# Two-layer graph kernel: the order of softmax weights and context rows where the two graphs meet

## The chip, the cores and the metric

The kernel runs on the 8 cores of one Trainium2 chip. The batch of 16 graphs is split over the cores, two graphs for each, and every core runs the same program on its own two graphs. The metric is the device time in microseconds of the slowest core. Engines are named as in the profile: PE is TensorE, with PEld its weight loads, DVE is VectorE, ACT is ScalarE, POOL is GpSimd, and SP is SyncE, which issues the transfers.

## What is computed

The input x is 16 x 512 x 384. Two residual blocks of a graph network follow one another, and the first has two layers. The change touches the second block only. The reference for it, cut to what matters (h is the normalised x, 512 x 384 for one graph):

```
u = einsum('bld,bmd->blm', h, h) / sqrt(384)
p = softmax(u, axis=-1)
delta = p * adjacency
attn = delta / (sum(delta, axis=2) + 1e-10)
h_left, h_self, h_right = h @ W.T + b, for three weights and biases
ctx = attn_above_diagonal @ h_left + diagonal(attn) * h_self + attn_below_diagonal @ h_right
o = relu(layer_norm(ctx) * gamma + beta)
x = x + o
```

## The kernel before

A graph has 512 rows, held as 4 blocks of 128 rows on the 128 partitions. The kernel counts stages: stages 0 to 3 are the two layers of the first block for the core's two graphs, stage 4 is the second block of the first graph, stage 5 that of the second graph. Each engine has one queue, and works through it in the order of the code. What the engines pass to one another goes by semaphores. The order of the work is that in which the calls stand in the code of each engine, written out by hand.

PSUM has eight banks. Four of them, `score0` to `score3`, hold the four 128 x 512 score blocks of a stage. The other four, `ring0` to `ring3`, go round over a list of jobs (`ring_jobs`): the values `hl`, `hr` and `hs` (the products with the left, right and self weights, four blocks each), the transposes `t`, and the context rows `c`. In the part that matters the jobs are hl 5, c 4, hr 5, hs 5, c 5, four blocks of each, so the bank of hr block b is that of c 4 block b, and the bank of hs block b is that of hr block b. A job may start when the job four before it has been read out (`wait_bank`).

All products are made in three matmuls (`mm3`, L676 to L678): each operand is a rounded high part and a low remainder, and high x high, high x low and low x high are summed. So every value that DVE, ACT or PE makes has to be split: ACT writes the high part, and DVE or POOL subtracts it for the low part. For the values of graph two `hr` this is `values_hi` on ACT (L473) and `values_lo` on DVE (L1208). For the weights it is `weight_hi_of` on ACT (L538, tile `d_hi`) and `weights_lo` on POOL (L375, tile `d_lo`). The low part of hr 5 goes to the tile that the profile names `ht_lo`, and hs 5 to `adjn`.

The softmax of stage s (4 or 5) goes so. DVE takes the row maximum of each score block (`maximum`, L1283) and negates it (`minus`, L1290). ACT makes a diagonal of the maxima (`max_diag`, L515) and the row sums of the exponentials (`sum_of_row`, L526). PE subtracts the maxima, now along the other axis, from the scores by one 512-column matmul for each block (`add_max`, L897). It waits there for `rows_summed`. ACT then takes the exponentials again (`exp_of`, L492, tile `td`). DVE multiplies by the adjacency and cuts out the diagonal (`weight_of`, L1261 to L1265: one 128 x 512 product and three 128 x 128 operations). ACT and POOL split the weight. `weight_hi_of(5, 0)` waits also for the last context block of stage 4, since `d_hi` is still read by it.

Context rows (`context`) take 15 matmuls for a block. DVE reads a finished block in `soft_row` (L1114, L1116, L995, L1122, L1000), which also gives the bank free. Then come the variance, an inverse root (`rsqrt`, L970 to L977), the scale and shift, and the residual sum. For graph two this is done block by block, mixed by hand: the string `TURNS` names which of several generators makes its next step. "n" is one block of the first graph's scaling (`norm_first_graph`, L1065), "0" to "3" is the next step of block 0 to 3 of the second graph, whose first step is `soft_row`. POOL adds the first graph's four scaled blocks to the residual (`add_rows`, L387) after ACT's relu (L663).

The calls that the change touches, as they stand before:

```
# TensorE
context(4, range(2)); add_max(5); context(4, range(2, NB)); values(5, "hr", 1); values(5, "hs", 2); context(5)
# ScalarE
for J in range(NB): values_hi(5, "hr", hr_hi[1], [J]); weight_hi_of(5, J)
# VectorE
for b in range(NB): finish(soft_row(4, b))
for J in range(NB): values_lo(5, "hr", hr_lo[1], hr_hi[1], [J]); weight_of(5, J)
```

Of the kernel before, what the change touches and what calls it, by code (L numbers as in the profile page):

```python
# [32 lines left out]
NB = S // P  # L33
# [8 lines left out]
RSQRT_GUESS, RSQRT_C1, RSQRT_C2 = float(0x5F08FD35), -2.04321474, 1.87620936  # L42


TURNS = "nnn0n00010010101020120121c313132132132323232c233232r3"

V_LIN, V_LN_A, V_LN_B, V_LEFT, V_RIGHT, V_SELF, V_GAMMA, V_BETA = 0, 2, 3, 4, 5, 6, 7, 8

# [39 lines left out]
def value_number(s, name, k):  # L88

    return 4 * s + k if s < 4 else 16 + 8 * (s - 4) + (4 if name == "hr" else 0) + k  # L90
# [16 lines left out]
def gnn_kernel(nc, x_in, adj_in, adjt_in, w_in, vec_in, lnab_in, out):  # L107
    with ExitStack() as ctx:
# [3 lines left out]
        def sem(name):  # L112
# [20 lines left out]
        hr_hi, hr_lo = ([r.rearrange("p (b v) -> p b v", b=NB) for r in pair]  # L133
                        for pair in ((mix[:, 0:NB * VW], htb[0][0][:, :]), (mix[:, NB * VW:2 * NB * VW], htb[0][1][:, :])))
# [105 lines left out]
        def job(name, s, k=0):  # L240

            return JOBS[name, s, k] + 1

        def bank(name, s, k=0):
            if (name, s) == ("t", 0):

                return score[k]
            return ring[JOBS[name, s, k] % 4]
# [7 lines left out]
        def weights_done(s, J):  # L256

            return count(s, J) - sum((s, J) > d for d in DVE_WEIGHTS)
# [183 lines left out]
        def _(act):  # L442
# [22 lines left out]
            def values_hi(s, name, hi, ks=range(NB)):  # L465
                for k in ks:
                    n = value_number(s, name, k)
                    if s < 4:
                        act.wait_ge(value_biased, n + 1)
                        act.activation(hi[:, k, 0:H], pt[:, n % 4, 0:H], ACT.Copy).then_inc(value_hi, 1)  # L470
                    else:
                        act.wait_ge(ring_full, job(name, s, k))
                        act.activation(hi[:, k, 0:H], bank(name, s, k)[:, 0:H], ACT.Copy).then_inc(value_hi, 1)  # L473
# [55 lines left out]
            def weight_hi_of(s, J):  # L529
                if (s, J) in DVE_WEIGHTS:  # L530
                    act.wait_ge(weight_done_dve, DVE_WEIGHTS.index((s, J)) + 1)
                else:
                    act.wait_ge(weight_done, weights_done(s, J))
                if s >= 4 and J == 0:

                    act.wait_ge(ring_full, job("c", s - 1, NB - 1))
                w = S if s < 4 else DW
                act.activation(d_hi[:, J, 0:w], td[:, J, 0:w], ACT.Copy).then_inc(weight_hi, 1)  # L538
# [18 lines left out]
            def self_values(s, bs=range(NB)):  # L557
                for b in bs:
                    act.wait_ge(ring_full, job("hs", s, b))
                    act.activation(hs[s % 2][:, b, :], bank("hs", s, b)[:, 0:H], ACT.Copy).then_inc(self_copied, 1)  # L560
# [93 lines left out]
            max_diag(5)  # L654
            for J in range(NB):
                exp_of(5, J)
            for J in range(NB):
                values_hi(5, "hr", hr_hi[1], [J])
                weight_hi_of(5, J)
            self_values(5)  # L660
            for b in range(NB):
                act.wait_ge(normed, b + 1)
# [11 lines left out]
        def _(pe):  # L674
# [110 lines left out]
            def context(q, bs=range(NB)):  # L785

                x = q % 2

                pe.wait_ge(*value_low(q, "hl", NB - 1))
                if q >= 4:  # L790
                    pe.wait_ge(*value_low(q, "hr", NB - 1))
                    pe.wait_ge(ones_done, 2 * (q - 3))
                for b in bs:
                    wait_bank("c", q, b)
                    cols = slice(b * P, (b + 1) * P)
                    terms = []
                    for J in range(NB):
                        if q < 4 or J > b:
                            terms.append((J, cols, hl_hi[x], hl_lo[x]))
                        elif J == b:  # L800
                            terms.append((J, cols, hl_hi[x], hl_lo[x]))
                            terms.append((J, slice(S, DW), hr_hi[x], hr_lo[x]))
                        else:
                            terms.append((J, cols, hr_hi[x], hr_lo[x]))
                    for n, (J, c, vh, vl) in enumerate(terms):
                        if b == 0:
                            pe.wait_ge(*weight_split(q, J))
                        m = mm3(bank("c", q, b)[:, 0:VW], (d_hi[:, J, c], d_lo[:, J, c]),
                                (vh[:, J, :], vl[:, J, :]), n == 0, n == len(terms) - 1)
                    m.then_inc(ring_full, 1)  # L810
# [121 lines left out]
            add_max(4)  # L932
            values_outer(5, "hl", 0, [2])
            soft_scores(5)
            context(4, range(2))
            add_max(5)
            context(4, range(2, NB))
            values(5, "hr", 1)
            values(5, "hs", 2)
            context(5)  # L940
# [3 lines left out]
        def _(dve):  # L944
# [18 lines left out]
            def finish(chain_of_steps):  # L963
                for _ in chain_of_steps:
                    pass
# [130 lines left out]
            def soft_sums(q):  # L1096

                dve.wait_ge(rows_summed, count(q - 4, NB - 1))

                dve.wait_ge(weight_done, weights_done(q, NB - 1))  # L1100
                return mark(dve.scalar_tensor_tensor(zc, exp_total, 1e-10, diag[:, q % 2, :], ALU.mult, ALU.add))
# [102 lines left out]
            def values_lo(s, name, lo, hi, ks=range(NB)):  # L1204

                for k in ks:
                    dve.wait_ge(value_hi, value_number(s, name, k) + 1)
                    dve.tensor_tensor(lo[:, k, 0:H], bank(name, s, k)[:, 0:H], hi[:, k, 0:H].bitcast(F32),  # L1208
                                      ALU.subtract).then_inc(value_lo_dve, 1)
# [45 lines left out]
            def weight_of(s, J):  # L1255

                x = s % 2
                t = td[:, J, :]
                lo, hi = J * P, (J + 1) * P
                dve.wait_ge(exp_done, count(s, J))  # L1260
                link(dve.tensor_tensor(t[:, 0:S], t[:, 0:S], adjt[x][:, J, :], ALU.mult))  # L1261
                dve.scalar_tensor_tensor(unread[:, :], t[:, lo:hi], 1.0, ident[:, :], ALU.mult, ALU.mult,  # L1262
                                         accum_out=diag[:, x, J:J + 1])
                dve.tensor_tensor(t[:, S:DW], t[:, lo:hi], above[:, :], ALU.mult)
                dve.tensor_tensor(t[:, lo:hi], t[:, lo:hi], below[:, :], ALU.mult).then_inc(weight_done, 1)  # L1265
# [128 lines left out]
                maximum(5, J)  # L1394
            minus(5, NB - 1)
            dve.wait_ge(dve_chain, first_sums)
            for b in range(NB):
                finish(soft_row(4, b))
            for J in range(NB):
                values_lo(5, "hr", hr_lo[1], hr_hi[1], [J])  # L1400
                weight_of(5, J)
            last_sums = soft_sums(5)
            scaling = soft_scale()
            for b in range(NB):
# [5 lines left out]
                     "n": norm_first_graph(), "c": centre_last(), "r": add_shared_block(1)}  # L1410
            for turn in TURNS:
                next(turns[turn], None)
# [31 lines left out]
```

## Time and profile before

| | |
|---|---|
| median of 3 runs | 291.08 us (290.76 to 291.2) |
| the profiled execution, its own time | 291.37 us |
| its span, slowest core (core 0) | 289.5 us |
| spans of the other cores | 284.9 to 289.0 us |
| busy on core 0 | PE 256.6 us, DVE 181.2, ACT 115.2, POOL 108.7 |
| granted clock of PE, mean of core 0 | 0.955 |

The span runs from a core's first instruction to its last, and the profiled execution's own time is 1.87 us longer than it. Times in rows count from the start of the span. "Idle before" is the time an engine did nothing ahead of a row, with what it then was released by. The granted clock is 1.00 at 2.4 GHz and 0.50 at 1.2 GHz.

### The profile page before, as it was taken

To read this page: it belongs to the slowest core of one execution; us is meant where nothing else is said; L and a number is where in the kernel's file an instruction comes from. 1 tells how busy PE (TensorE), PEld (TensorE's weight loads), DVE (VectorE), ACT (ScalarE), POOL (GpSimd) and SP (SyncE) were. 2 spreads that over 40 slices of the span, in tenths; PEclk is the share of its full clock that TensorE was granted. 3 is DMA by queue.
4 is the path that set the end of the run, shared out by engine and by line. 5 is a ranking of instruction groups with operands and counts; after the bars stand their busy time and mean duration, and the time that the engine had idled before them with its cause. 6 is when DMAs were issued, how large, how long until landed. Compare 5 with 4: busy or idle time off the path is not lost.

```text
span 289.5 us, 4768 instructions; the slowest of 8 cores (284.9 to 289.5 us)
## 1 busy us (share of the span) xinstructions
PE 256.6 (89%) x1398; PEld 237.4 (82%) x1398; DVE 181.2 (63%) x517; ACT 115.2 (40%) x211; POOL 108.7 (38%) x93
## 2 busy tenths in 40 slices
PE   5489999999999999999998979999999869977900
PEld 5378899889998899998987969999989859967900
DVE  2723564253755334675587978568865893659996
ACT  0453244434375421574334037333467462233220
POOL 2172058533089400295033819503050600233642
PEclk9959999999999999999999989999999997999965
DMA  6994005237101100000003110000000000000023
GB/s 142 304 303 143 0 0 182 57 94 164 44 3 13 69 0 3 0 0 3 0 0 85 37 45 2 1 0 2 0 2 2 0 0 2 0 1 2 13 97 109
DMA packets 8520, 13.93 MB, mean 48 GB/s; under 512 B 688, under 2 KB 6960, under 8 KB 8496
## 3 DMA queue, kind: packets, MB, share of 16 engines
q1 hardware_dynamic: 8496, 13.64, 16.3%
q8 instruction: 12, 0.20, 0.3%
q14 instruction: 12, 0.10, 0.1%
HBM read 12.06 MB, written 1.57 MB: 47 GB/s over the span
## 4 chain that ended last, share of the span: by engine, by line
PE 65%; DVE 16%; issue 9%; DMA 3%; ACT 3%; POOL 2%; DVEq 1%; SPq 1%; ACTq 0%; POOLq 0%
PE ring L676 11%; PE ring L678 11%; PE ring L677 11%; PE score L677 5%; PE score L676 5%; PE score L678 5%; PE ring L732 3%; PE ring L733 3%; PE ring L736 3%; DMA w_stage<-in_w 3%; DVE td L1261 2%; PE ring L825 2%; DVE unread L1262 1%; DVE xres L1071 1%; DVE td L1265 1%
## 5 line engine op out<-in xcount | busy, mean ns | idle before, releaser
L375 POOL TENSOR_TENSOR d_lo<-td,d_hi 128x512 fp32r<-128x512 f32 (+1 forms) x21 | 29.4, 1420 | 41.7 <-ACT d_hi L538 41.7
L381 POOL TENSOR_TENSOR td<-td,adjt 128x512 f32<-128x512 f32 x13 | 17.0, 1320 | 63.7 <-ACT td L487 63.7
L676 PE MATMUL ring<-w_hi,ht_hi 128*128 128x384 f32 x108 | 36.4, 337 | 0.0
L678 PE MATMUL ring<-w_hi,ht_lo 128*128 128x384 f32 x108 | 36.4, 337 | 0.0
L677 PE MATMUL ring<-w_lo,ht_hi 128*128 128x384 f32 x108 | 36.2, 335 | 0.0
L1201 DVE TENSOR_TENSOR mix<-ring,mix 128x512 fp32r<-128x512 f32 x24 | 15.8, 688 | 31.4 <-ACT mix L463 31.4
L676 PE MATMUL score<-ht_hi,mix 128*128 128x256 f32 (+2 forms) x96 | 31.9, 333 | 1.3 <-DVE mix L1201 1.3
L676 PE MATMUL ring<-hl_hi,d_hi 128*128 128x386 f32 x84 | 29.0, 346 | 3.2 <-ACT adjn L560 1.3
L677 PE MATMUL score<-ht_lo,mix 128*128 128x256 f32 (+2 forms) x96 | 31.6, 329 | 0.0
L678 PE MATMUL score<-ht_hi,mix 128*128 128x256 f32 (+2 forms) x96 | 31.4, 327 | 0.0
L362 POOL TENSOR_TENSOR w_lo<-w_stage,w_hi 128x1152 fp32r<-128x1152 f32 x7 | 19.2, 2743 | 31.0 <-ACT w_hi L449 31.0
L678 PE MATMUL ring<-hl_hi,d_lo 128*128 128x386 f32 x84 | 28.7, 342 | 0.0
L677 PE MATMUL ring<-hl_lo,d_hi 128*128 128x386 f32 x84 | 28.7, 341 | 0.0
L538 ACT ACTIVATE d_hi<-td 128x512 fp32r<-128x512 f32 (+1 forms) x24 | 15.7, 667 | 22.8 <-DVE td L1265 14.1
L463 ACT ACTIVATE mix<-ring 128x512 fp32r<-128x512 f32 x24 | 13.5, 599 | 23.7 <-PE ring L678 13.8
L676 PEld LDWEIGHTS score<-ht_hi,mix 128*128 128x128 f32 x96 | 18.5, 192 | 2.9 <-issue 1.6
L678 PEld LDWEIGHTS ring<-w_hi,ht_lo 128*128 128x128 f32 x108 | 20.3, 188 | 0.0
L676 PEld LDWEIGHTS ring<-w_hi,ht_hi 128*128 128x128 f32 x108 | 20.3, 188 | 0.0
L677 PEld LDWEIGHTS ring<-w_lo,ht_hi 128*128 128x128 f32 x108 | 20.3, 188 | 0.0
L676 PEld LDWEIGHTS ring<-hl_hi,d_hi 128*128 128x128 f32 x84 | 16.0, 191 | 4.2 <-issue 4.1
L677 PEld LDWEIGHTS score<-ht_lo,mix 128*128 128x128 f32 x96 | 18.4, 191 | 1.2
L678 PEld LDWEIGHTS score<-ht_hi,mix 128*128 128x128 f32 x96 | 18.3, 191 | 1.2
(169 smaller groups left out, 617.6 us busy)
## 6 DMA issues: line engine op xcount, KB each, us to landing
w_stage<-in_w SPq DMA_DIRECT2D x7, 576.0 KB, 4.2
adjt<-in_adjt SPq DMA_DIRECT2D x2, 1024.0 KB, 8.1
xres<-in_x SPq DMA_DIRECT2D x8, 192.0 KB, 6.5
vec<-in_vec SPq DMA_DIRECT2D x1, 960.0 KB, 7.9
vec<-in_vec SPq DMA_DIRECT2D x1, 768.0 KB, 10.7
out<-xres SPq DMA_DIRECT2D x1, 768.0 KB, 3.5
out<-xres SPq DMA_DIRECT2D x4, 192.0 KB, 2.1
adjt<-in_w SPq DMA_DIRECT2D x1, 576.0 KB, 9.4
```

Source lines behind the costliest of these rows:

```text
L362: pool.tensor_tensor(w_lo[:, n % 3, :, :], stage_of(n), w_hi[:, n % 3, :, :].bitcast(F32), ALU.subtract).then_inc(w_lo_done, 1)
L375: pool.tensor_tensor(d_lo[:, J, 0:w], td[:, J, 0:w], d_hi[:, J, 0:w].bitcast(F32), ALU.subtract).then_inc(weight_lo, 1)
L381: pool.tensor_tensor(td[:, J, 0:S], td[:, J, 0:S], adjt[s % 2][:, J, :], ALU.mult).then_inc(weight_done, 1)
L463: act.activation(hi[:, k, :], bank(name, s, k)[:, :], ACT.Copy).then_inc(mixed_hi, 1)
L538: act.activation(d_hi[:, J, 0:w], td[:, J, 0:w], ACT.Copy).then_inc(weight_hi, 1)
L676: pe.matmul(dst, a[0], b[0], start=start, stop=False)
L677: pe.matmul(dst, a[0], b[1], start=False, stop=False)
L678: return pe.matmul(dst, a[1], b[0], start=False, stop=stop)
L732: pe.matmul(bank(name, s, c)[:, :], w[0], high, start=k == 0, stop=False)
L733: pe.matmul(bank(name, s, c)[:, :], w[1], high, start=False, stop=False)
L736: m = pe.matmul(bank(name, s, c)[:, :], weight(slot, k, c * P, (c + 1) * P)[0], feat(s, k, 0, S)[1], start=False, stop=k == NC - 1)
L1201: dve.tensor_tensor(lo[:, k, :], bank(name, s, k)[:, :], hi[:, k, :].bitcast(F32), ALU.subtract).then_inc(mixed_lo, 1)
```

## The change

The first graph's four context blocks and the second graph's four weights were done one after the other on DVE. Now two weights stand between and behind the context rows, and the low parts of the hr values come two places later than they did. On ACT the high part of weight J stands ahead of the values of block J-1. On PE the second graph's maxima are subtracted behind three of the first graph's context blocks, not behind two. In `TURNS` one "0" goes behind the fourth "n". From ACT's last lines on, and so for all of PE and DVE, line numbers of the changed kernel are 2 higher.

```
-TURNS = "nnn0n00010010101020120121c313132132132323232c233232r3"
+TURNS = "nnnn000010010101020120121c313132132132323232c233232r3"
...
@@ scalar @@
-            for J in range(NB):
-                values_hi(5, "hr", hr_hi[1], [J])
+            weight_hi_of(5, 0)
+            for J in range(1, NB):
                 weight_hi_of(5, J)
+                values_hi(5, "hr", hr_hi[1], [J - 1])
+            values_hi(5, "hr", hr_hi[1], [NB - 1])
...
@@ tensor @@
-            context(4, range(2))
+            context(4, range(NB - 1))
             add_max(5)
-            context(4, range(2, NB))
+            context(4, [NB - 1])
...
@@ vector @@
-            for b in range(NB):
+            for b in range(NB - 1):
                 finish(soft_row(4, b))
-            for J in range(NB):
-                values_lo(5, "hr", hr_lo[1], hr_hi[1], [J])
+            weight_of(5, 0)
+            finish(soft_row(4, NB - 1))
+            weight_of(5, 1)
+            for J in range(2, NB):
+                values_lo(5, "hr", hr_lo[1], hr_hi[1], [J - 2])
                 weight_of(5, J)
+            values_lo(5, "hr", hr_lo[1], hr_hi[1], [2, 3])
```

On DVE, from the last instruction of the first graph's third context block on, the queue before was this (the rows with xhat, stats and moments are `soft_row`, those with td and unread `weight_of`, those with ht_lo `values_lo`):

```order
L1000 BN_AGGR moments<-stats 128x2 [waits dve_chain]
L1114 SCALAR_TENSOR_TENSOR xhat<-adjn,small,ring 128x384 [waits dve_chain,self_copied,ring_full]
L1116 TENSOR_TENSOR small<-small,ring 128x1
L995 BN_STATS stats<-xhat 128x6 [waits dve_chain]
L1122 SCALAR_TENSOR_TENSOR small<-small 128x1 [waits soft_read]
L1000 BN_AGGR moments<-stats 128x2 [waits dve_chain]
L1208 TENSOR_TENSOR ht_lo<-ring,ht_hi 128x384 [waits dve_chain,value_hi]
L1261 TENSOR_TENSOR td<-td,adjt 128x512 [waits exp_done]
L1262 SCALAR_TENSOR_TENSOR unread,small<-td,ident 128x128 [waits dve_chain]
L1264 TENSOR_TENSOR td<-td,above 128x128
L1265 TENSOR_TENSOR td<-td,below 128x128
L1208 TENSOR_TENSOR ht_lo<-ring,ht_hi 128x384 [waits value_hi]
```

and now, from the last instruction of weight 0 on, which follows the third context block, it is this:

```order
L1267 TENSOR_TENSOR td<-td,below 128x128
L1116 SCALAR_TENSOR_TENSOR xhat<-adjn,small,ring 128x384 [waits self_copied,ring_full]
L1118 TENSOR_TENSOR small<-small,ring 128x1
L997 BN_STATS stats<-xhat 128x6 [waits dve_chain]
L1124 SCALAR_TENSOR_TENSOR small<-small 128x1 [waits soft_read]
L1002 BN_AGGR moments<-stats 128x2 [waits dve_chain]
L1263 TENSOR_TENSOR td<-td,adjt 128x512 [waits dve_chain,exp_done]
L1264 SCALAR_TENSOR_TENSOR unread,small<-td,ident 128x128 [waits dve_chain]
L1266 TENSOR_TENSOR td<-td,above 128x128
L1267 TENSOR_TENSOR td<-td,below 128x128
L1210 TENSOR_TENSOR ht_lo<-ring,ht_hi 128x384 [waits value_hi]
L1263 TENSOR_TENSOR td<-td,adjt 128x512 [waits exp_done]
```

The third `soft_row` is followed by a whole weight, then come the fourth `soft_row` and another weight, and the first low part of the hr values stands behind both.

On ACT, behind the four exponentials of stage 5 (L492), the order before was values (ht_hi), weight (d_hi), in turn:

```order
L492 ACTIVATE td<-score 128x512 [waits max_added,weight_lo_dve]
L473 ACTIVATE ht_hi<-ring 128x384 [waits ring_full]
L538 ACTIVATE d_hi<-td 128x640 [waits weight_done,ring_full]
L473 ACTIVATE ht_hi<-ring 128x384 [waits ring_full]
L538 ACTIVATE d_hi<-td 128x640 [waits weight_done]
L473 ACTIVATE ht_hi<-ring 128x384 [waits ring_full]
L538 ACTIVATE d_hi<-td 128x640 [waits weight_done]
L473 ACTIVATE ht_hi<-ring 128x384 [waits ring_full]
L538 ACTIVATE d_hi<-td 128x640 [waits weight_done]
L560 ACTIVATE adjn<-ring 128x384 [waits ring_full] x4
```

and now it is, from the same exponential on:

```order
L492 ACTIVATE td<-score 128x512 [waits max_added,weight_lo_dve]
L538 ACTIVATE d_hi<-td 128x640 [waits weight_done,ring_full]
L538 ACTIVATE d_hi<-td 128x640 [waits weight_done]
L473 ACTIVATE ht_hi<-ring 128x384 [waits ring_full]
L538 ACTIVATE d_hi<-td 128x640 [waits weight_done]
L473 ACTIVATE ht_hi<-ring 128x384 [waits ring_full]
L538 ACTIVATE d_hi<-td 128x640 [waits weight_done]
L473 ACTIVATE ht_hi<-ring 128x384 [waits ring_full] x2
L560 ACTIVATE adjn<-ring 128x384 [waits ring_full] x4
```

Two weights go first, and two values stand together at the end, ahead of the self values (adjn).

On PE the four subtractions of the maxima stood behind the 30th matmul of context 4 (the last three of its block 1 here, then the first of block 2):

```order
L676 MATMUL ring<-hl_hi,d_hi 128x386
L677 MATMUL ring<-hl_lo,d_hi 128x386
L678 MATMUL ring<-hl_hi,d_lo 128x386
L897 MATMUL score<-maxdiag,minus_r 128x512 [waits diag_ready,rows_summed]
L897 MATMUL score<-maxdiag,minus_r 128x512 [waits rows_summed] x3
L676 MATMUL ring<-mix,d_hi 128x386 [waits value_lo_dve,value_lo,ones_done]
```

and stand now behind the 45th, with block 3 after them:

```order
L678 MATMUL ring<-hl_hi,d_hi 128x386
L679 MATMUL ring<-hl_lo,d_hi 128x386
L680 MATMUL ring<-hl_hi,d_lo 128x386
L899 MATMUL score<-maxdiag,minus_r 128x512 [waits diag_ready,rows_summed]
L899 MATMUL score<-maxdiag,minus_r 128x512 [waits rows_summed] x3
L678 MATMUL ring<-mix,d_hi 128x386 [waits value_lo_dve,value_lo,ones_done]
```

No instruction is added or removed on any engine; POOL's and SP's queues are as they were.

## Rows read from the trace of the kernel before

**Rows 1.** The page's first part: busy time, share of the span, instructions.

```profile
PE 256.6 (89%) x1398; PEld 237.4 (82%) x1398; DVE 181.2 (63%) x517; ACT 115.2 (40%) x211; POOL 108.7 (38%) x93
```

**Rows 2.** Timeline of PE: start us, us, engine, line, operation, idle before; maxima and context 4.

```profile
219.00 1.07 PE L897 MATMUL score<-maxdiag,minus_r 128*128 128x512 f32 x4
...
237.47 1.02 PE L897 MATMUL score<-maxdiag,minus_r 128*128 128x512 f32 x3 [1.34 <-ACT maxdiag L515]
...
239.14 0.51 PE L676 MATMUL ring<-mix,d_hi 128*128 128x386 f32 x1
...
242.87 0.34 PE L676 MATMUL ring<-hl_hi,d_hi 128*128 128x386 f32 x1
```

**Rows 3.** Timeline of DVE, same columns: context rows of the first graph.

```profile
236.48 0.61 DVE L1114 SCALAR_TENSOR_TENSOR xhat<-adjn,small,ring 128x384 f32<-128x384 f32 x1
...
238.29 0.61 DVE L1114 SCALAR_TENSOR_TENSOR xhat<-adjn,small,ring 128x384 f32<-128x384 f32 x1 [0.25 <-DVE moments L1000]
...
243.69 0.61 DVE L1114 SCALAR_TENSOR_TENSOR xhat<-adjn,small,ring 128x384 f32<-128x384 f32 x1 [3.84 <-PE ring L678]
```

**Rows 4.** Timeline of DVE: values and weights of the second graph.

```profile
249.12 0.68 DVE L1261 TENSOR_TENSOR td<-td,adjt 128x512 f32<-128x512 f32 x1
...
252.46 1.30 DVE L1261 TENSOR_TENSOR td<-td,adjt 128x512 f32<-128x512 f32 x1
...
259.99 0.56 DVE L1208 TENSOR_TENSOR ht_lo<-ring,ht_hi 128x384 fp32r<-128x384 f32 x1 [1.31 <-ACT ht_hi L473]
```

**Rows 5.** Timeline of ACT, same columns.

```profile
219.54 2.07 ACT L492 ACTIVATE td<-score 128x512 f32<-128x512 f32 x4 [0.37 <-PE score L897]
...
238.44 2.06 ACT L492 ACTIVATE td<-score 128x512 f32<-128x512 f32 x4
...
250.76 0.74 ACT L538 ACTIVATE d_hi<-td 128x640 fp32r<-128x640 f32 x1 [2.22 <-DVE td L1265]
```

**Rows 6.** Timeline of POOL, same columns.

```profile
251.65 1.57 POOL L375 TENSOR_TENSOR d_lo<-td,d_hi 128x640 fp32r<-128x640 f32 x1 [20.99 <-ACT d_hi L538]
...
269.34 4.42 POOL L387 TENSOR_TENSOR xres<-xhat,xres 128x384 f32<-128x384 f32 x4 [3.86 <-ACT xhat L663]
```

**Rows 7.** Timeline of PE: values of the second graph and context 5.

```profile
246.04 0.33 PE L750 MATMUL ring<-bias_rows,minus_r 128*128 128x384 f32 x1
...
260.70 0.41 PE L750 MATMUL ring<-bias_rows,minus_r 128*128 128x384 f32 x1 [1.91 <-DVE ht_lo L1208]
...
264.01 0.41 PE L676 MATMUL ring<-hl_hi,d_hi 128*128 128x386 f32 x1 [1.33 <-ACT adjn L560]
...
274.48 0.33 PE L678 MATMUL ring<-ht_hi,d_lo 128*128 128x386 f32 x1
```

**Rows 8.** Timeline of DVE: from the last weight to the end.

```profile
262.65 0.16 DVE L1101 SCALAR_TENSOR_TENSOR small<-small 128x4 f32<-128x4 f32 x1
...
263.94 1.56 DVE L971 TENSOR_TENSOR small<-small 128x4 f32<-128x4 f32 x1
...
267.96 1.68 DVE L1065 SCALAR_TENSOR_TENSOR xhat<-xhat,small,vec 128x384 f32<-128x384 f32 x3 [0.18 <-DVE small L977]
269.55 0.60 DVE L1114 SCALAR_TENSOR_TENSOR adjt<-adjn,small,ring 128x384 f32<-128x384 f32 x1
...
271.32 0.51 DVE L1122 SCALAR_TENSOR_TENSOR small<-small 128x1 f32<-128x1 f32 x1
...
277.51 0.61 DVE L1114 SCALAR_TENSOR_TENSOR adjt<-adjn,small,ring 128x384 f32<-128x384 f32 x1
...
285.62 1.49 DVE L1071 SCALAR_TENSOR_TENSOR xres<-adjt,xres 128x384 f32<-128x384 f32 x3
```

**Rows 9.** Windows, core 0: busy us of PE, PEld, DVE, ACT, POOL, PEclk, DMA share, GB/s.

```profile
239.00:243.00 4.00, 4.00 (x14) 3.90 (x14) 0.80 (x3) 1.50 (x4) 0.00 (x0) 0.57 0.01 4
256.00:264.00 8.00, 4.69 (x25) 3.81 (x24) 6.28 (x18) 2.47 (x5) 3.34 (x3) 1.00 0.00 0
```

**Rows 10.** Windows, core 4, same columns.

```profile
257.00:264.00 7.00, 6.08 (x21) 5.60 (x20) 6.18 (x21) 2.26 (x5) 1.93 (x1) 0.53 0.00 0
```

## The prediction

> **What bounds the kernel now.** I read the page's busy shares first: PE is busy for 89% of the span, DVE for 63% [rows 1]. Then I followed the chain of waits from the last instruction back, and it does not run on PE at the end. From the softmax sums of the second graph (DVE at 262.65) to the last residual row (285.62 + 1.49 = 287.11) DVE runs with hardly a gap [rows 8], while PE has made its last matmul at 274.48 [rows 7]. So the last 24.5 us are DVE's own work, with one condition: context block b of the second graph must be there when DVE wants it. What starts this stretch is the loop before it. DVE waits there for ACT 1.31 to 1.37 us each time round, ACT waits for DVE's weight, and POOL's `d_lo` holds up DVE's product: the 512-column product (L1261) takes 0.68 us at 249.12, and 1.30 us at 252.46, where POOL is at work from 251.65 to 253.22 [rows 4, 6]. It ends 0.54 us after POOL does. The loop goes round four times, a turn in about 4 us, though DVE's own part of a turn is only half of it.
>
> Two things keep the loop from starting. It waits for the hr values, which PE begins at 246.04 [rows 7]. And PE is late with these since it stands idle for 1.34 us ahead of the maxima (until 237.47), after which its clock falls: the 12 matmuls from 239.14 to 242.87 come 0.31 us apart, against 0.177 later (60 from 264.01 to 274.48) [rows 2, 7], and the granted clock is 0.57 from 239 to 243 [rows 9]; the two levels are 1.2 GHz (0.50) and 2.4 GHz (1.00). Meanwhile DVE idles for 3.84 us ahead of the third context block, at 243.69 [rows 3].
>
> **The change, part by part.** Nothing is added or removed, so the sum is made of start times. I take core 0, the slowest, and its clock from the profile.
>
> PE. Blocks 0 and 1 of context 4 end their issue at 235.96 (237.47 less 1.34, less 0.17 for the last matmul's end beyond the next one's start) [rows 2]. Block 2 now follows at once: 15 matmuls at 0.177 = 2.66, so 238.62. The maxima need the row sums of ACT, whose last ends where the exponentials begin, at 238.44 to 238.55 [rows 5]: met by under 0.1 us, so I cost the wait at nothing, and at 0.2 us if it misses. Four of them take 0.90 us (as from 219.00) [rows 2]: 239.52. Block 3 ends at 242.18, and hr starts there and not at 246.04: **3.9 us earlier** on PE.
>
> ACT. Its first exponential started 0.54 us after the first subtraction (219.00, 219.54), and four take 2.07 us [rows 2, 5]. So they end at 241.2, not 240.5, with DVE wanting the first at 241.9. Nothing is lost.
>
> DVE. A `soft_row` has a pitch of 1.81 us (236.48 to 238.29) [rows 3]. The third starts at 240.1, since its block is there at 238.9, and weight 0 at 241.9. Its high part starts on ACT 1.64 us after the product (249.12, 250.76), and POOL 0.89 us later (251.65) [rows 4, 5, 6]. So POOL works on low part 0 from 244.45 to 246.02. The fourth `soft_row` starts at 243.4, beside it. Its large operation reads PSUM, and the value remainders (L1208), which do too, took 0.56 us wherever they stood. But its small product L1122 has both operands in SBUF, and behind POOL's work in the tail such a one took 0.51 us at 271.32 [rows 8]. Here it comes at about 244.6 (an estimate: two of its three steps lie ahead of it, so two thirds of the pitch of rows 3), and must wait for POOL's end at 246.0. One third of the pitch less the product's own length is left behind it, some 0.3 us. If POOL did not hold it, the end of this step would come 0.4 us sooner; if POOL held the large operation too, some 0.5 us later. So the fourth `soft_row` is done at 246.3, and weight 1's product runs free behind it, at its short length: it ends at 246.95. Before, that product ended at 252.46 + 1.30 = 253.76 [rows 4]. From here the pattern is the old one (ACT high part, ACT values, DVE low values, DVE product behind POOL), **shifted by 6.8 us**: the last weight is done at 255.8 where it was at 262.6. One half turn is new: behind weight 3 the last two value blocks still have to go through ACT and DVE, 1.31 us of waiting and 2 x 0.47 us [rows 4]. So the sums start at 258.0 and not at 262.65 [rows 8]: **4.6 us earlier**.
>
> PE again, where the price is. hs block b takes the bank of hr block b and so waits for that block's low part. These come at 249.8, 253.7, 257.5 and 258.0 (low part 1 is what was 259.99, less 6.8, plus 0.47). PE has hr ready at 249.2. So it will **stand idle some 0.8 us ahead of hs block 0 and 2.1 us ahead of each of hs blocks 1 and 2**, where before it had one hole of 1.91 us [rows 7]. hs 2 starts at 257.75 (0.24 us after the low part, as at 260.70 after 259.99 + 0.47), two blocks take 3.75 us (20 matmuls at 0.177, and 0.2 us for the first behind a wait), and context 5 starts at 261.5, not 264.01: **2.5 us earlier**. Its 60 matmuls take 10.8 us (264.01 to 274.81) [rows 7], so block 3 is there at 272.3.
>
> The tail on DVE. From the sums to the first scaled block took 5.31 us (262.65 to 267.96), of which 1.4 us was one small product held up behind POOL (1.56 at 263.94, against 0.15 for its like) [rows 8]. Now POOL's last low part ends at 258.35, and the sums wait 0.35 us for it instead. So scaling starts at 258.0 + 0.35 + 3.9 = 262.3. The fourth "n" now comes ahead of block 0. It is issued at 263.9, while POOL's first residual sum (1.38 us after scaling starts, 269.34 against 267.96; 4.42 / 4 = 1.1 us) holds it until 264.8 [rows 6, 8]. So `soft_row` of block 0 starts at 265.3, not 269.55. The rest took 17.56 us (269.55 to 287.11), less 0.6 us for the fourth "n", which stood inside it (a third of 1.68). That gives 282.3: **4.8 us earlier**, if PE keeps its clock. Block 3 was wanted 7.96 us after block 0 (277.51); less 0.6 that is 272.7 now, and it is ready at 272.3, so PE has 0.4 us to spare, no more.
>
> The clock. Core 0 fell to 1.2 GHz behind its hole of 1.34 us [rows 2, 9], which the change closes. Core 4 shows what the other place can do: behind its hole of the hs stage it was at a granted clock of 0.53 for 7 us, with the same order of work [rows 10]. Core 0 had one hole of 1.91 us and one of 1.33 there and kept 1.00 [rows 9]. Now there are two of above 2 us within 6 us, and the slowest of eight cores decides. I take one stretch like that of rows 2: 12 matmuls cost 3.73 - 2.12 = 1.6 us more. Less the 0.4 us to spare, the end moves by 1.2 to 1.3 us. At the low end none, at the high end 7 us as on core 4, which is 3.2 us and would leave a gain of 2.0.
>
> **Sum:** -4.8 + 1.3 = -3.5 us against the profiled execution's 291.37, so 287.9. The median of the runs is 0.29 us lower, which gives **287.6**.
>
> The Trainium skill (Perfetto Trace Analysis, Optimization Strategies) says that in general the matmul engine is to be kept as highly used as possible, and that one should work on what blocks it. That speaks against this change, which opens wider holes on PE. By that rule the gain would be the 2.5 us by which context 5 starts earlier, and by the trace of DVE it is 4.8; it is the upper end of rival B. The trace sides with DVE: PE is done 12 us before the end [rows 7, 8].
>
> **The rivals.**
> A. *PE keeps its clock* and DVE's chain alone decides. For it: core 0 kept 1.00 through the hs stage [rows 9]. Against: the holes are larger now. -4.8 us: 286.3.
> B. *PE becomes the bound of the tail*, by two low stretches or by 7 us of one. DVE then waits for context blocks. For it: 0.4 us to spare, core 4's 7 us [rows 10]. Gain 1.9 to 2.5, so 288.9.
> C. *Slower than before.* Place: PE from hs block 2 on. If the holes drop the clock and it does not come back, each matmul costs 0.14 us more, and 20 of hs and 60 of context 5 give 11.4 us: 291.08 - 4.8 - 0.4 + 11.4 = 297.3. It turns into a loss from (4.8 + 0.4) / 0.14 = 37 such matmuls. Against it: matmuls without a hole brought the clock back within 4 us at 242.87, and core 4 had 21 in its low stretch.
> D. *The change doesn't do what it says.* If the maxima still waited, or POOL blocked DVE's `soft_row` and the following weight by turns of 1.5 us, DVE's chain would start from the same hr values as before and all that is left is within 0.5 us. Against: every start above has more than 0.1 us of room but one.
>
> **How the numbers follow.** One low stretch, gain 2.6 to 4.4: chance 0.50. A: 0.25. B: 0.18. C: 0.04. D: 0.03. The three runs spread over 0.44 us; 0.2% (0.6 us) is about what can be told from no change. Faster by more: 0.50 + 0.25 + 0.18 = 0.93. The same: D, 0.03. Slower: 0.04. The range leaves out C, D and the upper part of B, and below it takes in A with 0.5 us for a hold by POOL that may fall away: 285.7 to 289.3.
>
> **What would show it.** In the profile after: no idle time ahead of the maxima, and hr starting on PE near 242. No DVE wait of 3.8 us ahead of the third context block. The sums at about 258.0. Two waits of PE for `ht_lo`, each above 2 us. Context 5 starting between 261.5 and 263. PE's granted clock below 1 somewhere from 253 to 265 on the slowest core, and full if A holds. The forecast is wrong if the span shortens by less than 2.5 us while the sums start 4.6 us earlier (then the tail gave it back), or if the sums don't start earlier (then the loop was not what held DVE).

## The result, and the profile after

The changed kernel takes 286.96 us (median of 4 runs, 286.83 to 287.39) against 291.14 for the kernel before on the same chip: the ratio is 0.9862, with a 95% interval of 0.9845 to 0.9879, so 4.0 us less (3.5 to 4.5). The forecast was 287.6, in a range of 285.7 to 289.3. In a slower state of the chip the cores of one die are granted a lower clock: three of all the executions fell into it (307.8 us in e1 and in e3, 309.9 us in the kernel before), and the ratios leave them out. The spans of the eight cores, which were 284.9 to 289.5 us, are 281.5 to 285.2, and the slowest is now core 3:

```profile
core 0: 283.3 us, clock 0.974
...
core 3: 285.2 us, clock 0.968
```

PE's waits behind 225 us on core 3, the slowest (engine, line, waited for: us in total, times, longest). The wait ahead of the maxima (1.34 us in [rows 2]) is no longer in the list, and the values' line L752 now has two long waits:

```profile
PE ring L752 <- DVE ht_lo L1210: 3.4, 2, 1.9
PE ring L678 <- DVE d_lo L1276: 1.1, 1, 1.1
PE ring L678 <- POOL d_lo L375: 0.7, 1, 0.7
```

PE's timeline on core 3 has the four maxima at once, the first hr value at 243.33, and the two holes ahead of hs 1 and hs 2 that the prediction spoke of, of 1.49 and 1.88 us:

```profile
239.74 1.09 PE L899 MATMUL score<-maxdiag,minus_r 128*128 128x512 f32 x4
...
243.33 0.33 PE L752 MATMUL ring<-bias_rows,minus_r 128*128 128x384 f32 x1
...
253.75 0.41 PE L752 MATMUL ring<-bias_rows,minus_r 128*128 128x384 f32 x1 [1.49 <-DVE ht_lo L1210]
...
257.62 0.41 PE L752 MATMUL ring<-bias_rows,minus_r 128*128 128x384 f32 x1 [1.88 <-DVE ht_lo L1210]
```

DVE's timeline on core 3 is to be held against [rows 3, 4, 8]. The third context row waits 0.60 us and not 3.84. The small product L1124 takes 1.26 us beside POOL's first low part, which the second view shows from 244.47 to 246.04. The sums (L1103) start at 257.85, where they were at 262.65, the scaled blocks at 261.88, the second graph's first context row at 264.77 and its last at 272.40:

```profile
236.04 0.61 DVE L1116 SCALAR_TENSOR_TENSOR xhat<-adjn,small,ring 128x384 f32<-128x384 f32 x1
...
240.02 0.62 DVE L1116 SCALAR_TENSOR_TENSOR xhat<-adjn,small,ring 128x384 f32<-128x384 f32 x1 [0.60 <-PE ring L680]
...
244.80 1.26 DVE L1124 SCALAR_TENSOR_TENSOR small<-small 128x1 f32<-128x1 f32 x1
...
257.85 0.28 DVE L1103 SCALAR_TENSOR_TENSOR small<-small 128x4 f32<-128x4 f32 x1
...
261.88 2.96 DVE L1067 SCALAR_TENSOR_TENSOR xhat<-xhat,small,vec 128x384 f32<-128x384 f32 x4 [0.18 <-DVE small L979]
264.77 0.60 DVE L1116 SCALAR_TENSOR_TENSOR adjt<-adjn,small,ring 128x384 f32<-128x384 f32 x1
...
272.40 0.61 DVE L1116 SCALAR_TENSOR_TENSOR adjt<-adjn,small,ring 128x384 f32<-128x384 f32 x1
...
275.29 1.00 DVE L1136 SCALAR_TENSOR_TENSOR small<-moments,small 128x1 f32<-128x1 f32 x1
```

POOL on the same core, its first low part and its last residual sum:

```profile
244.47 1.57 POOL L375 TENSOR_TENSOR d_lo<-td,d_hi 128x640 fp32r<-128x640 f32 x1 [14.25 <-ACT d_hi L538]
...
275.29 0.99 POOL L387 TENSOR_TENSOR xres<-adjt,xres 128x384 f32<-128x384 f32 x1 [0.76 <-ACT adjt L672]
```

In the windows of core 3 (busy us of PE, PEld, DVE, ACT, POOL, then PEclk) the clock falls once, from 232 to 236.5, behind the two holes that stand ahead of all this in both kernels, and is at 1.00 through the hs stage:

```profile
232.00:236.50 4.50, 4.22 (x15) 4.25 (x16) 4.36 (x15) 2.44 (x8) 0.00 (x0) 0.62 0.00 0
236.50:250.00 13.50, 13.50 (x78) 13.33 (x77) 9.81 (x32) 5.54 (x12) 2.76 (x2) 1.00 0.01 1
250.00:262.00 12.00, 8.63 (x48) 8.05 (x48) 8.56 (x29) 4.36 (x9) 3.46 (x3) 1.00 0.00 1
```

**All cores side by side.** A core's own start shifts by more than 3 us from run to run, so I count from the start of the first graph's first context row on DVE (236.48 on core 0 before, 236.04 on core 3 after). The granted clock in the windows 228 to 240 and 240 to 250 tells three kinds of cores apart: no fall, an early fall (near 232, ahead of the maxima), a late one (near 239, behind the wait for them). Every cell is from the DVE timelines of the profiled executions, in us behind that start; cores of a kind agree within 0.15 us. The hs stage, near 257, can have a fall of its own. Before, it had one on cores 4 and 7, of 7 us [rows 10] and about half that, and these end at 49.12 and 49.10, like core 6 without any (49.11). In the changed kernel no core has it.

| kernel, kind of core | third context row | sums | first row of graph two | last row | last residual ends |
|---|---|---|---|---|---|
| before, no or early fall | 5.67 | 24.66 | 31.56 | 39.51 | 49.11 |
| before, late fall (cores 0, 2, 3) | 7.21 | 26.19 | 33.09 | 41.05 | 50.65 |
| changed, no fall (0, 1, 4, 7) | 3.63 | 21.25 | 28.17 | 35.80 | 45.40 |
| changed, early fall (2, 3, 5, 6) | 3.98 | 21.81 | 28.72 | 36.36 | 45.96 |
| e1, maxima moved only, no fall | 3.63 | 22.35 | 29.25 | 37.21 | 46.81 |
| e1, early fall | 3.98 | 23.91 | 30.82 | 38.77 | 48.38 |
| e2, interleaving only, late fall (0, 2 to 6) | 7.21 | 24.86 | 31.78 | 39.41 | 49.80 |
| e2, early fall and one in the hs stage (1, 7) | 5.69 | 23.33 | 31.15 | 39.06 | 49.29 |
| e5, pointer scalars, no fall | 3.62 | 20.86 | 27.77 | 35.03 | 43.42 |
| e6, values first, no fall | 3.63 | 18.38 | 26.53 | 34.16 | 43.76 |
| e7, both, no fall | 3.62 | 17.47 | 25.64 | 32.55 | 40.98 |

Some cores have 0.78 us more behind their last row (10.38 in place of 9.60 us): core 1 before, core 3 in the changed kernel and in e1, cores 0 and 7 in e8, and in e2 the six with the late fall (the other two have 10.23). On core 3 of the changed kernel DVE's variance L1136 and POOL's residual sum start within 0.01 us of each other (275.29 in both views above), and DVE loses: 1.00 us for an operation of 0.16. On core 5 they start as close (275.19 and 275.18), and the operation takes 0.16. The cells above leave this hold out, but for e2, where all cores have it.

### The profile page after: what moved, and what is told of

The parts are those of the page before. It is cut to its first block, busy times and chain, and to the rows that moved or that the text cites. A ratio compares the mean times of both kernels' runs of the same rounds, so it can differ in the third digit from the quotient of the medians.

```text
span 285.2 us, 4768 instructions; the slowest of 8 cores (281.5 to 285.2 us)
## 1 busy us (share of the span) xinstructions
PE 254.7 (89%) x1398; PEld 236.2 (83%) x1398; DVE 182.0 (64%) x517; ACT 115.2 (40%) x211; POOL 108.1 (38%) x93
## 3 DMA queue, kind: packets, MB, share of 16 engines
HBM read 12.06 MB, written 1.57 MB: 48 GB/s over the span
## 4 chain that ended last, share of the span: by engine, by line
PE 69%; DVE 12%; issue 8%; ACT 5%; DMA 3%; POOL 2%; DVEq 1%; SPq 1%; ACTq 0%; POOLq 0%
PE ring L678 13%; PE ring L680 13%; PE ring L679 13%; PE score L679 5%; PE score L678 5%; PE score L680 5%; PE ring L734 3%; PE ring L735 3%; PE ring L738 3%; DMA w_stage<-in_w 3%; PE ring L827 2%; ACT ht_hi L456 1%; DVE xres L1073 1%; DVE td L1263 1%; PE ring L752 1%
## 5 line engine op out<-in xcount | busy, mean ns | idle before, releaser
L678 PE MATMUL score<-ht_hi,mix 128*128 128x256 f32 (+2 forms) x96 | 31.4, 327 | 1.3 <-DVE mix L1203 1.3
L680 PE MATMUL score<-ht_hi,mix 128*128 128x256 f32 (+2 forms) x96 | 30.9, 322 | 0.0
L538 ACT ACTIVATE d_hi<-td 128x512 fp32r<-128x512 f32 (+1 forms) x24 | 15.7, 667 | 23.2 <-DVE td L1267 12.5
L678 PEld LDWEIGHTS score<-ht_hi,mix 128*128 128x128 f32 x96 | 18.1, 188 | 3.0 <-issue 1.8
L680 PEld LDWEIGHTS score<-ht_hi,mix 128*128 128x128 f32 x96 | 18.1, 188 | 1.1
```

The costliest lines, as they stand in the source:

```text
L678: pe.matmul(dst, a[0], b[0], start=start, stop=False)
L680: return pe.matmul(dst, a[1], b[0], start=False, stop=stop)
```

## The experiments

All start from the changed kernel but e1, which starts from the kernel before. Times are medians; the ratios are against the kernel before on the same chip, with 95% intervals. The kernel before took 291.14 us beside the changed kernel, 290.46 beside e1, e2, e3 and e5, and 290.95 beside e4 and e6 to e8. So medians of different groups compare only to within some 0.7 us, and the ratios and the rows above are the surer measure.

**e1: only TensorE's order.**

```
 (kernel before, tensor)
-            context(4, range(2))
+            context(4, range(NB - 1))
             add_max(5)
-            context(4, range(2, NB))
+            context(4, [NB - 1])
```

> The kernel before with only TensorE's order changed: the second graph's maxima are subtracted behind three context blocks. Theory 1 (what holds the loop is the late start of the hr values on TensorE): hr starts 3.9 us earlier, the loop of values and weights keeps its old order and starts 3.9 us earlier with it, no idle time ahead of the maxima, so 287.2 us, and the rest of the change is worth under 0.5 us. Theory 2 (what counts is that VectorE's waits in the loop are filled by context rows): the loop takes as long as before and TensorE only waits elsewhere, gain under 1 us, so above 290.

Measured: ratio 0.9958 (0.9943 to 0.9972), 1.2 us less and not 3.9. Neither number of theory 1 nor its claim that the rest is worth under 0.5 us held: the whole change is worth 4.0. The trace says why. Core 0's DVE timeline, its first context row and its low part of hr 0 (L1208):

```profile
235.87 0.61 DVE L1114 SCALAR_TENSOR_TENSOR xhat<-adjn,small,ring 128x384 f32<-128x384 f32 x1
...
244.21 0.56 DVE L1208 TENSOR_TENSOR ht_lo<-ring,ht_hi 128x384 fp32r<-128x384 f32 x1 [0.76 <-ACT ht_hi L473]
```

And the same two on core 3:

```profile
236.42 0.61 DVE L1114 SCALAR_TENSOR_TENSOR xhat<-adjn,small,ring 128x384 f32<-128x384 f32 x1
...
246.32 0.56 DVE L1208 TENSOR_TENSOR ht_lo<-ring,ht_hi 128x384 fp32r<-128x384 f32 x1 [0.76 <-ACT ht_hi L473]
```

Core 0 has no fall of the clock, and its first low part starts 8.34 us behind its first context row; on core 3, with the early fall, it is 9.90. The low part waits for PE in a straight line, so each microsecond that PE loses shows. Before, the early fall was free (4, 5 and 7 end like core 6, which had none), since PE then waited for ScalarE's row sums in any case. So e1 is worth 49.11 - 46.81 = 2.3 us on a core without a fall, but 0.7 us on one with the early fall, and the slowest of eight is one of these. My 3.9 was the difference from a late fall: it holds for cores like core 0 alone (26.19 to 22.35 at the sums).

**e2: all but TensorE's order.**

```
 (changed kernel, tensor)
-            context(4, range(NB - 1))
+            context(4, range(2))
             add_max(5)
-            context(4, [NB - 1])
+            context(4, range(2, NB))
```

> The changed kernel with TensorE's old order: the maxima stand behind two context blocks again, VectorE, ScalarE and the turns stay as changed. Theory 1: the third context block comes to VectorE at about 243.7 again, weight 1 ends 3.2 us earlier than before but the new half turn at the end of the loop takes 2.25 us back, so a gain of about 1.2 us, 289.9. Theory 2: most of the 4.2 us, below 288.5.

Measured: ratio 0.9973 (0.9961 to 0.9986), 0.8 us less. That is theory 1's side. The rows say more than the time. The sums come 1.33 us earlier than before on cores of the same kind (24.86 against 26.19, 23.33 against 24.66), which is theory 1's 1.2 us, and on the cores with the late fall the last row comes 1.64 us earlier. But all eight cores then meet POOL's residual sum, so that the end comes only 0.85 us earlier. On core 0, DVE and then POOL:

```profile
277.16 0.98 DVE L1136 SCALAR_TENSOR_TENSOR small<-moments,small 128x1 f32<-128x1 f32 x1
```

```profile
277.14 0.99 POOL L387 TENSOR_TENSOR xres<-adjt,xres 128x384 f32<-128x384 f32 x1 [0.76 <-ACT adjt L672]
```

So the two parts give 1.2 and 0.8 us apart and 4.0 together, and the rows show where the rest was. On cores where the falls cost nothing the parts nearly add: at the sums the maxima's place gives 2.31 us (24.66 to 22.35) and the interleaving 1.33, and the two together give 3.41. What each part lacks by itself is the way past the falls. Without the new order on PE the late fall stays (on six of eight cores in e2, on none in e1 and in the changed kernel). Without the interleaving the early one costs 1.56 us at the sums (e1), with it 0.56.

**e3: the old string of turns.**

```
-TURNS = "nnnn0000...
+TURNS = "nnn0n000...
```

> The changed kernel with the old string of turns: the first step of the second graph's block 0 stands ahead of the fourth scaled block. The context block is there 0.6 us after the third scaled block is done, so VectorE waits 0.6 us and then scales the fourth block inside the chain of block 0. Expected within 0.4 us of the changed kernel, 286.6 to 287.4. If the order matters, it is because VectorE's fourth scaling meets GpSimd's sums: then 287.9 or more.

Measured: 287.17 us, ratio 0.9872 (0.985 to 0.9894), the same as the changed kernel within the noise. On cores without a fall the last residual ends at 45.41 against 45.40: the turn alone is worth nothing. But e3 showed by chance what the forecast had built on. On cores 2 and 4 the clock fell in the hs stage. Core 2, two windows (columns as above):

```profile
254.00:258.00 4.00, 2.10 (x12) 1.81 (x11) 2.69 (x9) 2.26 (x5) 1.54 (x1) 0.96 0.00 0
258.00:262.00 4.00, 4.00 (x16) 4.00 (x15) 3.39 (x13) 0.76 (x2) 0.00 (x0) 0.61 0.00 0
```

DVE's timeline on the same core, the scaled blocks and the first context row of graph two:

```profile
260.62 1.68 DVE L1067 SCALAR_TENSOR_TENSOR xhat<-xhat,small,vec 128x384 f32<-128x384 f32 x3 [0.18 <-DVE small L979]
264.40 0.61 DVE L1116 SCALAR_TENSOR_TENSOR adjt<-adjn,small,ring 128x384 f32<-128x384 f32 x1 [2.11 <-PE ring L680]
```

DVE waits 2.11 us for PE ahead of block 0, where it waits 0.54 on core 3, and the last residual ends at 46.94 on both cores, 1.53 us later than on cores 3 and 5. The holes ahead of this fall were 0.71, 1.55 and 1.90 us, with blocks of 1.8 us between them. Cores 3 and 5 kept their clock with the same ones (0.71, 1.56 and 1.89 us on core 3). With the old turns DVE wants block 0 some 0.6 us sooner than the changed kernel does, so this price is for e3. For the changed kernel's turns cores 1 and 7 of e2 have it: their last row comes 15.7 us behind the sums, and 14.55 on the cores that kept the clock there, so 1.2 us.

**e4 and e5: what GpSimd holds up.** e5 writes five operations on `small` with one tensor and a pointer scalar (a per-partition scalar that is read from memory) where they had two tensors, in the places where they work on one column; e4 only the first of the five.

```
-mark(dve.scalar_tensor_tensor(eps_den[:, c], den[:, c], 1e-12 * RSQRT_SCALE, den[:, c], ALU.mult, ALU.mult))
+mark(dve.tensor_scalar(eps_den[:, c], den[:, c], 1e-12 * RSQRT_SCALE, den[:, c], ALU.mult, ALU.mult))
 (e5 also: uvar where it is one column, and three in rsqrt_column)
-dve.scalar_tensor_tensor(p, t, RSQRT_C1, t, ALU.add, ALU.mult)
+dve.tensor_scalar(p, t, RSQRT_C1, t, ALU.add, ALU.mult)
...
```

> The changed kernel, with the one-column operations of the second graph's variance and inverse root (and the small product in each context row) written with one tensor operand and a pointer scalar, in place of two tensor operands; same arithmetic. If VectorE's small products are held up by GpSimd only because both operands are tensors in SBUF: the product of 1.26 us beside the first low part falls under 0.3 us (worth 0.4 us, since the 512-column product behind it then waits instead), and in the tail the holds of 0.7 to 1.0 us at four places go, of which those behind the last context block count: 1.0 to 2.0 us less than the changed kernel, 285.0 to 286.0. If the holds come from elsewhere: no change, or up to 0.5 us more, as each such form takes 0.06 us longer.

> The changed kernel with one of the pointer-scalar edits only, the small product in each context row (five of its eight rows are free of GpSimd). Beside the first low part it saves 0.4 us; in the tail the holds of this product (0.77 and 0.74 us) go but the next operation with two tensor operands takes the wait over at least once. Expected 0.4 to 1.2 us less than the changed kernel, against the 3 us less of all the pointer-scalar edits.

Measured: e5 284.08 us, ratio 0.9785 (0.9765 to 0.9805); e4 285.6 us, ratio 0.9809 (0.9789 to 0.983). e5 beats its expectation of 285.0 to 286.0, and e4, 1.4 us below the changed kernel, lies a little past its own. Core by core e5 gains 1.98 us and e4 1.0. On the slowest core the hold of 0.78 us by POOL's residual sum is gone as well: no core of either run has it. DVE's L1124 of the fourth row in e5, on its slowest core, 5:

```profile
244.59 0.20 DVE L1124 TENSOR_SCALAR small<-small 128x1 f32<-128x1 f32 x1
```

And POOL's first low part there:

```profile
244.28 1.57 POOL L375 TENSOR_TENSOR d_lo<-td,d_hi 128x640 fp32r<-128x640 f32 x1 [14.25 <-ACT d_hi L538]
```

0.20 us, under POOL, where it was 1.26. In e4, e5 and e7 this form takes 0.19 to 0.20 us on every core, beside POOL or not. The sums come 0.4 us earlier (20.86 against 21.25), which is what the prediction gave for POOL not holding it, and the stretch from the last row to the end falls from 9.60 to 8.39 us. e4 ends at 44.42, between the two.

**e6: the values taken first in the loop.** This goes at what the change left, DVE and ACT waiting for one another.

```
 (scalar)
             weight_hi_of(5, 0)
+            values_hi(5, "hr", hr_hi[1], [0])
             for J in range(1, NB):
+                values_hi(5, "hr", hr_hi[1], [J])
                 weight_hi_of(5, J)
-                values_hi(5, "hr", hr_hi[1], [J - 1])
-            values_hi(5, "hr", hr_hi[1], [NB - 1])
 (vector)
-            weight_of(5, 1)
-            for J in range(2, NB):
-                values_lo(5, "hr", hr_lo[1], hr_hi[1], [J - 2])
+            for J in range(1, NB):
+                values_lo(5, "hr", hr_lo[1], hr_hi[1], [J - 1])
                 weight_of(5, J)
-            values_lo(5, "hr", hr_lo[1], hr_hi[1], [2, 3])
+            values_lo(5, "hr", hr_lo[1], hr_hi[1], [NB - 1])
```

> The changed kernel with the values in the loop taken as soon as TensorE has them: ScalarE makes the high parts of hr 0 and 1 ahead of weight 1, hr 2 ahead of weight 2, hr 3 ahead of weight 3, and VectorE takes low part J-1 ahead of weight J. If what bounds the loop is that VectorE and ScalarE wait for each other (1.31 us a turn), the waits for ScalarE go, GpSimd's hold of the product stays at up to 1.3 us a turn, the sums start 2 to 3 us earlier than in the changed kernel (21.3 us behind the first context row there), hs block 2 no longer waits near 2 us, and the time is 284 to 285.5. If the loop is bound by the work of VectorE and GpSimd, within 0.5 us of the changed kernel.

Measured: 285.09 us, ratio 0.979 (0.9765 to 0.9815). DVE's waits for ACT's `ht_hi` are gone (4.3 us in three waits in the changed kernel, none here), PE has no wait in the hs stage on core 0 and one of 0.42 us on the cores without a fall, and the sums start at 18.38. What is left in the loop is POOL. Two rows of DVE's timeline on core 0, the slowest:

```profile
249.57 1.52 DVE L1264 SCALAR_TENSOR_TENSOR unread<-td,ident 128x128 f32<-128x128 f32 x1
...
255.69 1.53 DVE L972 TENSOR_SCALAR small<-small 128x4 int32<-128x4 int32 x1
```

And the two low parts of POOL that hold them:

```profile
249.38 1.57 POOL L375 TENSOR_TENSOR d_lo<-td,d_hi 128x640 fp32r<-128x640 f32 x1 [3.27 <-ACT d_hi L538]
...
255.60 1.59 POOL L375 TENSOR_TENSOR d_lo<-td,d_hi 128x640 fp32r<-128x640 f32 x1 [1.54 <-ACT d_hi L538]
```

The product L1264 takes 1.52 us at 249.57, and ends with POOL's low part to 0.15 us; beside no POOL work it takes 0.29. The operation L972 took 0.16 us in the changed kernel (258.66, core 3). Here POOL's last low part holds it, and so the first row of graph two comes 8.15 us behind the sums and not 6.92: of the 2.9 us gained at the sums 1.6 are left at the end (43.76 against 45.40). The second DVE row shows that not only operations with two tensors are held: see the last section.

**e7: e5 and e6 together.**

> The two edits together: the values taken first in the loop, and the pointer scalars in the one-column operations. If they act in different places (loop and tail), the gains add but for the 0.4 us that the pointer form gave in the loop: 282.3 to 283.6. If one takes up the other's slack: 284.

Measured: 282.87 us (282.19 to 283.41), ratio 0.9712 (0.9685 to 0.9739). The gains add, and a little more: 4.4 us on cores without a fall (45.40 to 40.98), where e5 gave 1.98 and e6 1.64. This beats both kernels: 8.4 us less than before, 4.1 us less than the changed kernel.

**e8: less work for TensorE at the end.**

```
 (tensor, context, q == 5)
-m = mm3(bank("c", q, b)[:, 0:VW], (d_hi[:, J, c], d_lo[:, J, c]), (vh[:, J, :], vl[:, J, :]), ...)
+pe.matmul(bank("c", q, b)[:, 0:VW], d_hi[:, J, c], vh[:, J, :], start=n == 0, stop=False)
+m = pe.matmul(bank("c", q, b)[:, 0:VW], d_lo[:, J, c], vh[:, J, :], start=False, stop=n == len(terms) - 1)
```

> The changed kernel with the second graph's context rows made of two products in place of three: the product of the values' low part with the weights' high part is left out, so TensorE's last stage has 40 matmuls and not 60 and its last block is there 3.5 us sooner. If VectorE's own chain sets the end from the sums on: within 0.4 us of the changed kernel. If TensorE is the bound of the tail: 0.9 to 3.5 us faster.

Measured: 287.33 us, ratio 0.9871 (0.9845 to 0.9897), no faster. On core 1, PE's last matmul is at 267.51 and DVE's last context row of graph two at 271.87:

```profile
267.51 0.34 PE L812 MATMUL ring<-ht_hi,d_lo 128*128 128x386 f32 x1
```

DVE's timeline there, the first and the last context row of graph two:

```profile
264.23 0.60 DVE L1121 SCALAR_TENSOR_TENSOR adjt<-adjn,small,ring 128x384 f32<-128x384 f32 x1
...
271.87 0.61 DVE L1121 SCALAR_TENSOR_TENSOR adjt<-adjn,small,ring 128x384 f32<-128x384 f32 x1
```

PE is 4.0 us ahead of DVE there, and the last residual ends 45.43 us behind the first context row, against 45.42 on core 1 of the changed kernel. So DVE's chain sets the end, on cores whose clock holds. On cores 3, 4 and 7 the clock fell in the hs stage (0.86 from 250 to 262) as in e3, and with a third of context 5 taken away it cost nothing: their last row comes even 0.67 us sooner (35.14 against 35.82). Block 0's small product (L1129) shows how. On core 1 POOL's sums hold it, and it takes 0.76 us at 265.42. On core 3 DVE first waits 0.68 us for PE (row at 264.01), and then the product takes 0.14 at 265.20. So some 0.7 us of DVE's tail are holds by POOL, which come or go with the moment at which DVE arrives.

## Why the prediction came out as it did

**What bounds the end: right.** e8 takes a third of PE's last stage away and the time stays. The sums, not PE's last value, start the tail.

**PE's order: right, and the wait is as small as said.** The maxima wait for nothing, and on cores without a fall the third context row comes 3.63 us behind the first (3.62 by the prediction's 240.1). The hr values start 7.3 us behind the first context row on core 3, against 5.7 in the prediction: core 3 has the early fall, which the prediction, made on core 0, did not have. Without it they start at 5.75.

**GpSimd and the fourth context row: right.** 1.26 us measured beside POOL's low part (1.4 was reckoned: from 244.6 to 246.0), and e5 gives the 0.4 us that the prediction named for its absence.

**The loop: right, with smaller holes.** The sums were put 21.5 us behind the first row; they are at 21.25 without a fall and 21.81 with the early one. The holes ahead of hs 0, 1 and 2 were put at 0.8, 2.1 and 2.1 us; they are 0.7, 1.55 and 1.88 without a fall, and on core 3 there is none ahead of hs 0 and then 1.49 and 1.88. So the two waits "each above 2 us" did not come.

**The tail: right but for 0.4 us.** The end was put 45.8 us behind the first row if PE keeps its clock (282.3 - 236.48); it is 45.40 without a fall. Of this 0.25 lies ahead of the sums. PE's last matmul is at 34.97 and DVE wants its block at 35.79, so the 0.4 us to spare were right too.

**The clock: this step missed.** "I take one stretch like that of rows 2", worth 1.3 us, in the hs stage of the slowest core. In the profiled execution no core fell there, which was rival A. What made up the difference on the slowest core was something else: the early fall costs 0.56 us in the new order (45.96 against 45.40), which nothing in the old order showed, and POOL's residual sum holds DVE's variance for 0.78 us. Together that is 1.34 us, and so the forecast's number came out near by other terms than its own: that it is so near is luck. The price itself was right in size: where the fall did come it cost 1.2 us with the changed kernel's turns (e2) and 1.53 in e3. The fall of core 4 before, from which the high end was taken, had cost nothing: there PE's last matmul was at 38.69, 2.2 us later than on core 6, and still ahead of DVE's row at 39.51. Whether the fall came in the three executions that were not profiled can't be told from their mean clocks.

**The split that I expected of e1: wrong.** I took the late fall of core 0 (1.54 us between the kinds of cores before) for the general case. Of the 50.63 - 45.40 = 5.2 us that core 0's kind gains at the end, 1.5 is the late fall that goes; the maxima's place gives 2.3 and the interleaving 1.4 more. On cores with the early fall it is 0.7 and 2.4, since weights and context rows on DVE cover PE's lost time where the bare loop does not. The slowest of eight is what counts, and it is a core with a fall.

The Trainium skill's rule that the matmul engine be kept as used as possible (Perfetto Trace Analysis, Optimization Strategies) would have given 2.5 us. PE's share is 89% in both kernels, and the time fell by 4.0, while the hs stage went from one hole of 1.9 us to holes of 0.7, 1.55 and 1.88; here the measurement speaks for DVE's chain.

## What to carry to other kernels

Cost a move of work on the core that has no disturbance, on each kind of disturbed core, and then take the slowest: a step that is worth 2.3 us on a quiet core gave 1.2 on the chip, and a second, worth 1.3 us at the sums, gave 0.8. Together they gave 4.0, since the first does away with one fall of the clock and the second hides the other. Where two engines hand each other pieces in turn, look at which piece could have been taken while waiting: taking the values as soon as they were there was worth another 1.9 us by the medians, and 1.6 core by core. And small operations beside another engine's long one are worth rewriting for their operands: a form with one tensor and a pointer scalar, at 0.20 us, was held on no core of e4, e5 and e7.

## What the runs showed of the hardware

A VectorE operation of 0.14 to 0.29 us takes up to 1.5 us beside one GpSimd subtraction of 1.57 us, and ends within 0.2 us of its end; where POOL makes three of them in a row, for 5.0 us, a 128 x 128 product takes 1.64 (L1267 at 228.74 on core 3 of the changed kernel). The Trainium skill (SBUF — State Buffer, Who interferes with whom) names two causes, two SBUF inputs, or a mode that uses both ports, into which `tensor_scalar` can enter. The runs show held operations of both kinds. L1264 and L1124 have two tensors. In e6 L972, a `tensor_scalar` with one tensor and two constants on 128 x 4 elements, takes 1.53 us at 255.69, while POOL works from 255.60 (the rows under e6). The same operation on one column (L984) takes 0.14 to 0.16 us beside POOL in the changed kernel and in e4 to e7, so the two constants alone are not what is held. That L972 ran in a mode with both ports is not shown by any run. The form with one constant and one pointer scalar was not held beside POOL, at 0.20 us (e5), nor was a sum with one of its two operands in PSUM (L1118, 0.15 us).

The clock of PE fell behind holes that are each under 2 us: in e3 behind 0.71, 1.55 and 1.90 us, on two of eight cores, with the same program and the same holes on cores 3 and 5. The fall cost 1.53 us at the end there, and nothing in the kernel before, where PE had more time to spare. It came on two cores in the kernel before, two in e2, three in e8 and none in the changed kernel. Two executions of one kernel can thus differ by this on a core, with nothing in the program to tell them apart.
